# Two stacked residual RNN layers: GpSimd takes a chunk's states in parts of 5, 5, 5 and 1 steps in place of 4, 4, 4 and 4

## What was changed

The parts in which GpSimd takes the states, in `split_x1` and in `add_states`, have 5, 5, 5 and 1 steps. There are four of them as before. ScalarE's waits for a free place in h_chunk, at the first step of each part, move with them.

```diff
-    PARTS = tuple(slice(u, u + 4) for u in range(0, U, 4))
+    PARTS = (slice(0, 5), slice(5, 10), slice(10, U - 1), slice(U - 1, U))
```

## The program it belongs to

```python
def layer(x, h0, Wx, Wh, b):                 # N=2, T=2048, D=H=512, float32
    xw = jnp.einsum('ntd,dh->nth', x, Wx) + b
    def step(prev_h, xw_t):
        next_h = jnp.tanh(prev_h @ Wh + xw_t)
        return (next_h, next_h)
    _, hs = jax.lax.scan(step, h0, jnp.swapaxes(xw, 0, 1))
    return jnp.swapaxes(hs, 0, 1)

x = x + layer(x, cond, L0_Wx, L0_Wh, L0_b)
x = x + layer(x, cond, L1_Wx, L1_Wh, L1_b)
```

## The kernel as it stood

| What | us |
| --- | --- |
| Time, median of 3 (lowest to highest) | 3579.34 (3579.21 to 3579.48) |
| The profiled execution | 3578.24 |
| Its span | 3576.4 |
| PE busy | 3555.8 (99%) |
| ScalarE busy | 2765.6 (77%) |
| VectorE busy | 2467.5 (69%) |
| GpSimd busy | 701.0 (20%) |
| Idle time of PE before the recurrent matmuls, L454 | 8.4 |
| Idle time of PE before the projection matmuls, L437 | 0.4 |

### Profiler output for the unedited kernel

One profiled execution on the slowest core, in us unless ns is written; L12 is line 12 of the kernel. 1 busy time (PEld: TensorE's weight loads), 2 busy tenths in 40 slices (PEclk: granted clock), 3 DMA queues, 4 the chain that ended last, 5 costly groups with the idle time before them and its releaser, 6 DMA issues.

```text
span 3576.4 us, 332694 instructions
## 1 busy us (share of the span) xinstructions
PE 3555.8 (99%) x139842; PEld 3543.3 (99%) x139842; DVE 2467.5 (69%) x16488; ACT 2765.6 (77%) x20578; POOL 701.0 (20%) x2957
## 2 busy tenths in 40 slices
PE   7999999999999999999999999999999999999999
PEld 7999999999999999999999999999999999999999
DVE  6666666666666666666666666666666666666666
ACT  6777777777777777777777777777777777777777
POOL 2211112111211121112111211112111211121111
PEclk9999999999999999999999999999999999999999
DMA  3000000000000000000000000000000000000000
GB/s 142 0 0 0 0 0 0 0 0 0 23 0 0 0 0 0 0 0 0 0 23 0 0 0 0 0 0 0 0 0 23 0 0 0 0 12 0 6 3 3
DMA packets 3962, 21.11 MB, mean 6 GB/s; under 512 B 472, under 2 KB 1008, under 8 KB 3312
## 3 DMA queue, kind: packets, MB, share of 16 engines
q1 hardware_dynamic: 3952, 20.99, 1.5%
HBM read 12.60 MB, written 8.39 MB: 6 GB/s over the span
## 4 chain that ended last, share of the span: by engine, by line
PE 99%; DVE 0%; DMA 0%; ACT 0%; issue 0%; SPq 0%; POOLq 0%; ACTq 0%
PE banks L454 92%; PE banks L437 7%; DMA w_f_x<-wx 0%; DVE w_part_h L365 0%; DVE z_sum L395 0%; DVE w_part_x L365 0%; DVE h_wide L401 0%; ACT h_wide L317 0%; ACT h_banks L319 0%; DVE b_tmp L353 0%; DVE b_rest L358 0%; DVE b_part L356 0%; ACT w_part_x L300 0%; SPq L168 0%; POOLq L53 0%
## 5 line engine op out<-in xcount | busy, mean ns | idle before, releaser
L454 PE MATMUL banks<-h_wide,w_part_h 128*128 128x32 f16 x131584 | 3313.6, 176 | 8.4 <-DVE h_wide L401 7.0
L454 PEld LDWEIGHTS banks<-h_wide,w_part_h 128*128 128x128 f16 x131584 | 3301.9, 96 | 10.3 <-DVE h_wide L401 8.6
L317 ACT ACTIVATE h_wide<-z_sum 128x4 f16<-128x4 f32 x8224 | 1700.4, 207 | 803.9 <-DVE z_sum L395 284.1
L395 DVE TENSOR_REDUCE z_sum<-banks 128x4 f32<-128x24 f32 x8224 | 1499.5, 182 | 946.7 <-PE banks L454 278.9
L401 DVE TENSOR_TENSOR h_wide<-h_banks,h_wide 128x4 f16<-128x4 f32 x8224 | 1294.3, 157 | 155.1 <-ACT h_banks L319 1.6
L319 ACT ACTIVATE h_banks<-z_sum 128x4 f32<-128x4 f32 x8224 | 1301.0, 158 | 0.0
L324 ACT ACTIVATE h_chunk<-z_sum 128x8 f32<-128x8 f32 x4112 | 795.0, 193 | 0.0
L229 POOL TENSOR_TENSOR x_part<-x_next,h_chunk 128x32 f16<-128x32 f32 x512 | 129.1, 252 | 2657.4 <-ACT h_chunk L324 2657.4
L437 PE MATMUL banks<-x_part,w_part_x 128*128 128x64 f16 x8256 | 282.4, 193 | 0.4 <-DVE z_sum L395 0.4
L437 PEld LDWEIGHTS banks<-x_part,w_part_x 128*128 128x128 f16 x8256 | 259.1, 98 | 10.9 <-issue 0.4
L242 POOL TENSOR_TENSOR X<-X,h_chunk 128x32 f32 (+1 forms) x512 | 128.3, 251 | 79.2 <-ACT h_chunk L324 26.0
(11 more groups left out here) (19 smaller groups left out, 15.4 us busy)
## 6 DMA issues: line engine op xcount, KB each, us to landing
X<-x_t SPq DMA_DIRECT2D x1, 8064.0 KB, 27.0
out_t<-X SPq DMA_DIRECT2D x3, 2048.0 KB, 7.6
w_f_x<-wx SPq DMA_DIRECT2D x4, 512.0 KB, 4.6
w_f_h<-wh SPq DMA_DIRECT2D x4, 512.0 KB, 5.9
out_t<-X SPq DMA_DIRECT2D x1, 1024.0 KB, 4.4
out_t<-X SPq DMA_DIRECT2D x1, 512.0 KB, 2.8
out_t<-X SPq DMA_DIRECT2D x1, 256.0 KB, 2.0
X<-x_t SPq DMA_DIRECT2D x1, 128.0 KB, 4.2
```

The lines of the kernel that those rows point to most:

```text
L317: nc.scalar.activation(h_part[l][(u + 1) % 2][:, half(h), HI, :], z[:, half(h), :], ACT.Tanh, scale=1.0 / WSCALE)
L395: nc.vector.tensor_reduce(z_sum[l][u % 2][:, half(h), :], z_terms(l, h, u), AX.XY, ALU.add).then_inc(sum_ready[l][h], 1)
L454: last = nc.tensor.matmul(banks[:, at:at + NW], w_part["h", l][:, k, w, m * P:(m + 1) * P], h_wide[l][odd][:, k, :], start=(hk, m % MH, k, ...
```

## Expected

TensorE, busy 99% of the span, was taken to bound the kernel; 128 turns times 0.13 us are 16.6 us, and 3579.3 less 16.6 is 3562.7 us, with 3559 to 3570 as the range.

## On the chip

The edit saved 0.52% of the run time.

The median is 3560.64 us (3559.98 to 3561.23, 6 runs) against 3579.33 before in runs on the same chip (3578.7 to 3580.19, 6 runs): the ratio is 0.9948, with a 95% interval of 0.9938 to 0.9959. That is 18.7 us less, or 0.146 us in each of the 128 turns. The profiled execution's span went from 3576.4 to 3558.2 us.

The account below looks back on a forecast made before the run.

Parts of the forecast that it names:

- The place and the mechanism: Between two chunks, the second 32 of 64 projection matmuls, layer 1's, make TensorE wait for GpSimd's last low parts.
- The hold of 0.15 us: At the 33rd projection weight load, due at 1834.23 and begun at 1834.38, TensorE was held 0.15 us.
- How much sooner the release comes: In GpSimd's last part, three operations in a row each take 0.05 us less, so the release comes 0.15 earlier.
- A rival: GpSimd's time is nearly fixed below 32 elements: gain only about 3 us, time 3576; no separate chance given.
- The cut from 0.15 to 0.13 for a fixed cost: Of the 0.15 us stall per turn only 0.13 was taken, since GpSimd operations this small may have a fixed cost.
- The larger parts cost nothing: GpSimd's 5-step part before the last needs about 1.1 us, against about 1.6 us a step, so no cost.

## Afterwards

### Why the prediction came out right, and which terms were off

The main cause of the outcome: TensorE, which sets the end, was held about 0.15 us in each of 128 turns in the middle of the 64 projection matmuls, because the last four of 16 states of layer 1's input were still going through three GpSimd operations. With one state left for the end, the release comes 0.19 us sooner (0.66 us after the part's start, not 0.85), the hold is gone, and the time falls by 18.7 us, or 128 times 0.146. The 64 weight loads took 2.08 us before and 1.93 after; the projection matmuls' busy time fell by 18.8 us with the same count and length of each.

- **The place and the mechanism: right.** The prediction read the hold from the weight loads' starts (the 33rd due at 1834.23, seen at 1834.38), although the page shows 0.4 us of idle time for those matmuls. It said that the page counts almost none of the hold as idle time; that holds for the matmuls' row, but the row of their weight loads had 10.9 us of idle time before and has 0.5 after, a part of the hold that could be seen in the page itself. With seven-step and four-step parts ahead, the adds of layer 1 as before, and only the last part at one step, the kernel took 3560.41 us. With the parts of the change and the copy back to X put ahead of the subtraction that releases TensorE, it took 3583.24. Only the instant of the release decides.
- **The hold of 0.15 us: right.** The time says 0.146.
- **How much sooner the release comes (0.15 us forecast): too small, by two errors that partly cancel.** The prediction took 0.05 us off each of three operations, 0.15 in all, from 252 ns at 32 elements and 456 at 128. An operation of 8 took 207 ns, so it is 0.045 from each in busy time, about 0.12 along the chain, whose first two operations overlap a little. What it left as it was, the wait between the sum's end and the subtraction, fell from 0.145 to 0.078 us. The sum is 0.19. A rival said that an operation's time is nearly fixed below 32 elements, so that only 3 us would be gained. Most of it is fixed, 207 of 252 ns, but the 45 ns that go are nearly the 50 that were estimated.
- **The cut from 0.15 to 0.13 for a fixed cost: wrong.** The hold closed wholly, with about 0.05 us to spare. The 2 us between the 3562.7 forecast and the 3560.64 measured are this term. Without the shorter wait the chain would have been about 0.73 us, 0.02 over the 0.71 that TensorE leaves free, and the time about 3563, an estimate. That the forecast of 3562.7 stands so near this is in part luck: 0.03 us too much taken off the operations was met by 0.02 us given up for a fixed cost. The rest of the gain came from the shorter wait, which the prediction left out.
- **The larger parts cost nothing: right.** The 5-step part ran from 1822.90 to 1823.99, 1.09 us for an estimate of 1.1, and left GpSimd 0.51 us idle before the last part. The prediction allowed 1.6 us a step beside GpSimd's 5.39 us of idle time before a part of four. That idle time alone gives 1.35; the 1.6 is right as the 6.40 us from one part's start to the next (1827.02 to 1833.42 before the change) over four. GpSimd's busy time rose from 701.0 to 713.9 us and showed nowhere in the time.

The Trainium skill, page "GPSIMD Engine Reference", section 3.1 "Elementwise — side-by-side cycle accounting", gives about 2.6 cycles an element for a two-input operation beside a dispatch cost of each instruction; at the 1.2 GHz of its section 1 that is an estimate of 2.2 ns an element. The traces agree: from 32 to 128 elements the subtraction grew by 204 ns, 2.1 ns an element, and from 8 to 32 by 45 ns, 1.9 an element, on a base of about 190 ns.

The Trainium skill, page "TensorE: Matmul & The Clock Gate", section "Wait — 56ns, not 53.3ns?", says that the starts of back-to-back matmuls at 2.4 GHz are one cycle per column plus about 2.5 ns apart, and never closer than about 25 ns. For 64 columns that is 26.7 plus 2.5, an estimate of 29.2 ns. The traces agree: at a granted clock of 1.00 the projection's loads, with 64 columns a matmul, came every 0.029 us, and in the kernel before 1024 recurrent matmuls of 32 columns took 25.59 us, 25 ns each.

At 0.029 us each, layer 0's 32 projection matmuls last 0.93 us; GpSimd's last part begins 0.10 to 0.11 us after their first load, and 0.11 to 0.12 pass from its release to the load that waited. What is left for the part's three operations is about 0.71 us, and that is the length beyond which every kernel run here was held: 0.76, 0.85, 0.89 and 0.92 us cost 0.051, 0.146, 0.177 and 0.210 us a turn. These are last parts of two steps, of four (the kernel before), of one with the copy ahead, and of five.

### What to carry to other kernels

When a producer hands its work to a saturated engine in parts, what counts is the length of the last part, from its last input to the release, against the work that the consumer still has; size that part alone, and let the others be as large as they can be while each is done before the next is due (here the part ahead of the last, of five or seven steps, still left GpSimd 0.51 or 0.41 us idle). Look for such holds in the starts of the weight loads, since the matmuls' own idle column can read 0.4 us while 18.7 us are lost. The loads' idle column shows only a part: 10.9 us before the change, and 0.5 in a kernel with two steps in the last part that still lost 6.6 us. Once the loads run without a gap, a shorter chain has nothing left to give, and moving anything ahead of the release costs it in full beyond the slack (here 0.05 us).

### What the runs showed of the hardware that was not expected

The wait between a GpSimd operation's end and the next one that waits for its semaphore depended on the operation that waits. It was 0.143 to 0.146 us before a subtraction over 2 to 7 steps, 0.078 before one over a single step, also where the sums before it were of two steps and only the subtraction was cut into single steps (10.0 us of idle time over 128), and 0.164 before a one-step copy (20.7 us over 126). The one-step subtraction has one dimension fewer in its access pattern than the longer ones; that this is the reason is an argument from the runs, and as the copy has no more dimensions and waits longest, it can't be the whole of it. The cause stays open. This wait was 0.07 of the 0.10 us between two steps and one in the last part, more than the elements.
